# One pool of eight PSUM banks with a table of users, a first product ordered by operand, and four consecutive tokens per partition

## What was changed

- The eight PSUM banks become one pool. `BANK_ORDER` gives, for each step of TensorE that fills a bank, in the order of PE_ORDER, which bank it takes; it waits until that bank's last user has been read. Scores, `turn`, `values` and `fc2` take part in this too.
- In the first q and k product the passes are ordered by operand: hi x hi of both outputs waits only for the high parts, then lo weights x hi, then hi weights x lo.
- 15 dummy products instead of 19 at the start, and 2 instead of 5 between the first steps.
- x, adj and out are laid out with four consecutive tokens per partition (`(p t)` in place of `(t p)`): a partition's rows of x lie 2 KB together in each load of two tiles (before: separate rows of 1 KB) and its rows of adj 2 KB together (before: 512 B). Key columns are permuted to match, by a strided read where GpSimd makes the mask.
- PE_ORDER, ACT_ORDER, DVE_ORDER and POOL_ORDER are new lists of the same kinds of steps.

The diff, with the lists cut to their beginnings and TensorE's end ("..." marks what is left out):

```diff
@@ -28,112 +28,118 @@
...
-WARM_UP = 19
+WARM_UP = 15
...
+BANK_ORDER = [
+    0, 1, 2, 3, 4, 5, 6, 7, 0, 1, 3, 2, 5, 6, 7, 0, 1, 3, 2, 6, 4, 5, 1, 3, 0, 2, 7, 6, 4, 5,
...
 PE_ORDER = [
-    ('xT', 0, 0), ('warm', 0, 0), ('warm', 0, 0), ('warm', 0, 0), ('xT', 0, 1), ('warm', 0, 0),
-    ('warm', 0, 0), ('qk', 0, 0), ('qk', 0, 2), ('scores', 0, 0), ('qk', 0, 3), ('scores', 0, 1),
-    ('v', 0, 0), ('scores', 0, 2), ('turn', 0, 0), ('turn', 0, 1), ('xT', 1, 0), ('scores', 0, 3),
-    ('turn', 0, 2), ('v', 0, 1), ('scores', 0, 4), ('turn', 0, 3), ('xT', 1, 1), ('scores', 0, 5),
-    ('turn', 0, 4), ('turn', 0, 5), ('qk', 1, 0), ('scores', 0, 6), ('turn', 0, 6), ('turn', 0, 7),
...
-    ('fc1', 1, 7), ('next', 0, 3), ('fc2', 1, 4), ('fc2', 1, 5), ('fc2b', 1, 4), ('nextb', 0, 3),
-    ('fc2', 1, 6), ('fc2b', 1, 5), ('fc2', 1, 7), ('fc2b', 1, 6), ('fc2b', 1, 7), ('next', 1, 0),
-    ('next', 1, 1), ('next', 1, 2), ('nextb', 1, 0), ('nextb', 1, 1), ('nextb', 1, 2), ('next', 1, 3),
-    ('nextb', 1, 3),
+    ('xT', 0, 0), ('warm', 0, 0), ('xT', 0, 1), ('warm', 0, 0), ('qk', 0, 0), ('qk', 0, 2),
+    ('qk', 0, 3), ('scores', 0, 0), ('scores', 0, 1), ('scores', 0, 2), ('xT', 1, 0), ('v', 0, 0),
+    ('v', 0, 1), ('turn', 0, 0), ('xT', 1, 1), ('scores', 0, 3), ('scores', 0, 4), ('turn', 0, 1),
+    ('qk', 1, 0), ('turn', 0, 2), ('scores', 0, 5), ('turn', 0, 3), ('qk', 1, 1), ('turn', 0, 4),
+    ('turn', 0, 5), ('qk', 1, 2), ('turn', 0, 6), ('turn', 0, 7), ('scores', 0, 6), ('scores', 0, 7),
+    ('values', 0, 0), ('turn', 0, 8), ('scores', 1, 0), ('scores', 1, 1), ('values', 0, 1), ('turn', 0, 9),
...
+    ('fc2', 1, 5), ('fc2', 1, 6), ('fc2b', 1, 4), ('fc2', 1, 7), ('nextb', 0, 3), ('fc2b', 1, 5),
+    ('fc2b', 1, 6), ('fc2b', 1, 7), ('next', 1, 0), ('next', 1, 1), ('next', 1, 2), ('next', 1, 3),
+    ('nextb', 1, 0), ('nextb', 1, 1), ('nextb', 1, 2), ('nextb', 1, 3),
 ]
...
 DVE_ORDER = [
     ('stats1', 0, 0), ('stats1', 0, 1), ('normx', 0, 0), ('normx', 0, 1), ('wqkv', 0, 0), ('x', 0, 0),
-    ('wqkv', 0, 1), ('x', 0, 1), ('stats1', 1, 0), ('k', 0, 0), ('q', 0, 0), ('normx', 1, 0),
-    ('wqkv', 0, 2), ('mask', 0, 0), ('mask', 0, 1), ('stats1', 1, 1), ('invert', 0, 0), ('mask', 0, 2),
-    ('mask', 0, 3), ('invert', 0, 1), ('q', 0, 1), ('invert', 0, 2), ('k', 0, 1), ('invert', 0, 3),
...
+    ('wqkv', 0, 1), ('x', 0, 1), ('wqkv', 0, 2), ('stats1', 1, 0), ('k', 0, 0), ('q', 0, 0),
+    ('stats1', 1, 1), ('normx', 1, 0), ('k', 0, 1), ('mask', 0, 0), ('mask', 0, 1), ('mask', 0, 2),
+    ('invert', 0, 0), ('mask', 0, 3), ('mask', 0, 4), ('mask', 0, 5), ('normx', 1, 1), ('v', 0, 0),
+    ('invert', 0, 1), ('q', 0, 1), ('invert', 0, 2), ('x', 1, 0), ('x', 1, 1), ('invert', 0, 3),
...
@@ -154,7 +160,8 @@
     TILES = HEADS * QT
     ALL = BATCHES * TILES
     SCALE = DH ** -0.5
-    WORK_BANKS = 3
+    BANKS = 8
+    WARM_BANK = 7
     RING = 8
     HID_RING = 3
     W_PARTS = 4
@@ -250,12 +257,7 @@
         z_rows = [mask[:, 0].bitcast(F32).rearrange("p a b -> p (a b)").rearrange("p (t d) -> p t d", t=QT), n_rows]
         w_raw_sq = hid[:, :, :].rearrange("p a b -> p (a b)").rearrange("p (w c n) -> p w c n", w=3, c=DC)
 
-        score_ps = [bank(f"score_ps{i}") for i in range(2)]
-        pT_ps = [bank(f"pT_ps{i}") for i in range(2)]
-        o_ps = bank("o_ps")
-        work_ps = [bank(f"work_ps{i}") for i in range(WORK_BANKS)]
-
-        fc2_ps = [score_ps, pT_ps]
+        banks = [bank(f"bank{i}") for i in range(BANKS)]
 
 
         x_in = [[sem(f"x{b}_in{i}") for i in range(2)] for b in range(BATCHES)]
@@ -339,20 +341,44 @@
             return 2 * pair + r, t
 
 
-        TURNS = ("xT", "qk", "v", "shift", "wo", "yT", "nT", "attn", "fc1", "next")
-        WORK = [step for step in PE_ORDER if step[0] in TURNS]
-        WORK.insert(WORK.index(("qk", 0, 0)) + 1, ("qk", 0, 1))
+        TURNS = ("xT", "qk", "v", "shift", "turn", "values", "wo", "yT", "nT", "attn", "fc1", "next")
+        def takers(step):
+
+            kind, b, j = step
+            if kind == "scores":
+                return [("scores", b, 2 * j + r) for r in range(2)]
+            if step == ("qk", 0, 0):
+                return [("qk", 0, 0), ("qk", 0, 1)]
+            if kind in ("fc2", "fc2b"):
+                return [step] if j == 0 else []
+            return [step] if kind in TURNS else []
+
+        def lay_banks():
+
+            bank_at, before, last = {}, {}, {}
+            for taker, i in zip([taker for step in PE_ORDER for taker in takers(step)], BANK_ORDER, strict=True):
+                bank_at[taker], before[taker], last[i] = i, last.get(i), taker
+            return bank_at, before
+
+        bank_at, taken_before = lay_banks()
 
         def bank_of(kind, b, j):
-            return work_ps[WORK.index((kind, b, j)) % WORK_BANKS]
+            return banks[bank_at[kind, b, j]]
+
+        def fc2_bank(b, c):
+            return bank_of(("fc2", "fc2b")[c], b, 0)
 
 
         READ_BY = {"xT": (xT_lo_done, 2), "v": (v_lo_done, 2), "shift": (shift_made, 1),
                    "wo": (x1_done, 2), "yT": (yT_done, DC), "nT": (nT_lo_done, DC), "attn": (a_whole_done, DC),
-                   "fc1": (gelu_done, HC), "next": (z_done, QT)}
+                   "turn": (pT_lo_done, TILES), "values": (o_added, HEADS), "fc1": (gelu_done, HC), "next": (z_done, QT)}
 
         def bank_read(kind, b, j):
 
+            if kind == "scores":
+                return masked_done, at(TILES, b, j)
+            if kind in ("fc2", "fc2b"):
+                return y2_lo_done, at(DC, b, ("fc2", "fc2b").index(kind))
             if kind == "qk":
 
                 return (k_lo_done if j % 2 else q_lo_done), at(PAIRS, b, j // 2)
@@ -361,16 +387,16 @@
 
         def bank_free(kind, b, j):
 
-            before = WORK.index((kind, b, j)) - WORK_BANKS
-            return (bank_read(*WORK[before]),) if before >= 0 else ()
+            before = taken_before[kind, b, j]
+            return (bank_read(*before),) if before else ()
 
         block = ctx.enter_context(nc.Block())
 
         @block.sync
         def _(sp):
-            x_d = x.rearrange("b (t p) d -> b p t d", p=P)
-            adj_d = adj.rearrange("b (t p) k -> b p t k", p=P)
-            out_d = out.rearrange("b (t p) d -> b p t d", p=P)
+            x_d = x.rearrange("b (p t) d -> b p t d", t=QT)
+            adj_d = adj.rearrange("b (p t) k -> b p t k", t=QT)
+            out_d = out.rearrange("b (p t) d -> b p t d", t=QT)
             wqkv_d = w_qkv.rearrange("(c p) n -> p c n", p=P)
             def load_x(b):
                 for i in range(2):
@@ -461,7 +487,7 @@
 
             def keep_warm(b, j):
 
-                mm(o_ps[:], warm[:, 0:P], warm, start=True, stop=True)
+                mm(banks[WARM_BANK][:], warm[:, 0:P], warm, start=True, stop=True)
 
             def y_transposes(b, c):
                 transposes(take_bank("yT", b, c), normed, c, b, y_done, yT_ready)
@@ -485,13 +511,25 @@
             def first_qk_products():
 
                 ps = [take_bank("qk", 0, j) for j in range(2)]
-                pe.wait_ge(wqkv_lo_done, 1)
+
+                def passes(u, js, w, xT, opens=False, closes=False):
+                    half = slice(u * HALF * P, (u + 1) * HALF * P)
+                    for j in js:
+                        for c in range(DC):
+                            last = mm(ps[j][:, half], w[:, c, j * P:(j + 1) * P], xT[:, c, half],
+                                      start=(opens and c == 0), stop=(closes and c == DC - 1))
+                    return last
+
+                pe.wait_ge(wqkv_hi_done, 1)
                 for u in range(2):
-                    half = slice(u * HALF * P, (u + 1) * HALF * P)
+                    pe.wait_ge(xT_hi_done, at(2, 0, u))
+                    passes(u, (1, 0), wqkv_hi, xT_hi, opens=True)
+                    if u == 0:
+                        pe.wait_ge(wqkv_lo_done, 1)
+                    passes(u, (1, 0), wqkv_lo, xT_hi)
                     pe.wait_ge(xT_lo_done, at(2, 0, u))
                     for j in (1, 0):
-                        last = split_product(ps[j][:, half], both(wqkv_hi, wqkv_lo, lambda w, c: w[:, c, j * P:(j + 1) * P]),
-                                             both(xT_hi, xT_lo, lambda w, c: w[:, c, half]), DC)
+                        last = passes(u, (j,), wqkv_hi, xT_lo, closes=True)
                         if u == 1:
                             last.then_inc(first_qk_ready[j], 1)
 
@@ -521,23 +559,18 @@
 
                     pe.wait_ge(q_lo_done, at(PAIRS, b, pair))
                     pe.wait_ge(k_lo_done, at(PAIRS, b, pair))
-                if g >= 1:
-
-                    pe.wait_ge(masked_done, 2 * g)
+                ps = [take_bank("scores", b, 2 * m + r) for r in range(2)]
                 tile = slice(t * P, (t + 1) * P)
                 for i, (q, k) in enumerate(((q_hi, k_hi), (q_hi, k_lo), (q_lo, k_hi))):
                     for r in range(2):
                         rows = slice(DH * r, DH * (r + 1))
```

(73 more changed lines are left out.)

63 lines of the change are left out of this document (22 added, 41 removed), and 37 rows, old and new, of tables (ACT_ORDER, BANK_ORDER, DVE_ORDER, PE_ORDER).

## What the kernel has to compute

```python
h = layernorm(x)
q, k, v = heads(h @ Wq), heads(h @ Wk), heads(h @ Wv)          # 4 heads of 64
sim = where(adj, q @ k.T / 8, -max)                            # 512 x 512 per head
x = x + (softmax(sim) @ v) @ Wo + bo
n = layernorm_without_affine(x)
y = n * ln_g + ln_b
a = y @ attn_w.T + attn_b + n_in                               # n_in: the normalised rows that the FFN takes as its x
f = gelu(a @ fc1_w[e].T + fc1_b[e]) @ fc2_w[e].T + fc2_b[e]    # expert e of this core
out = x + gelu(f @ next_w.T + next_b)
```

## The kernel as it stood

| | before |
|---|---|
| time, median of 3 runs | 150.07 us (149.94 to 150.28) |
| the profiled execution's own time | 150.06 us |
| its span, slowest core (all cores) | 148.3 us (147.4 to 148.3) |
| TensorE matmul busy (PE) | 141.2 us, 95% |
| TensorE weight loads (PEld) | 110.5 us, 74% |
| VectorE busy (DVE) | 106.4 us, 72% |
| ScalarE busy (ACT) | 95.2 us, 64% |
| GpSimd busy (POOL) | 66.1 us, 45% |
| DMA | 6510 packets, 6.58 MB; 6242 packets under 2 KB |
| chain that ended last | PE 71%, DVE 12%, DMA 6%, issue 5%, ACT 3% |

### One profiled run, no edit

How to read it: one execution, slowest core, us unless ns; L and a number is a source line. 1 busy time by engine, 2 the same in 40 slices (tenths; PEclk the granted TensorE clock), 3 DMA queues, 4 the chain that set the end, 5 groups by cost and what they waited for, 6 DMA issues and landing times.

```text
span 148.3 us, 2444 instructions; the slowest of 8 cores (147.4 to 148.3 us)
## 1 busy us (share of the span) xinstructions
PE 141.2 (95%) x796; PEld 110.5 (74%) x796; DVE 106.4 (72%) x272; ACT 95.2 (64%) x190; POOL 66.1 (45%) x85
## 2 busy tenths in 40 slices
PE   6999989899999999997999999999999999999991
PEld 2368567568767667895788888898888888888891
DVE  0777989999989988999999737838867281305163
ACT  3063769997799788627697997571654594247151
POOL 3308059484996995528035999993500000000000
PEclk9999999999999999999999999999999999999998
DMA  4799380000000007300000000000000000101104
GB/s 139 170 267 288 56 256 0 0 0 2 0 7 0 0 2 174 109 4 0 0 0 0 4 0 0 0 2 2 4 0 0 0 0 4 35 0 35 35 11 166
DMA packets 6510, 6.58 MB, mean 44 GB/s; under 512 B 481, under 2 KB 6242, under 8 KB 6498
## 3 DMA queue, kind: packets, MB, share of 16 engines
q1 hardware_dynamic: 6498, 6.43, 15.4%
HBM read 5.38 MB, written 1.05 MB: 43 GB/s over the span
## 4 chain that ended last, share of the span: by engine, by line
PE 71%; DVE 12%; DMA 6%; issue 5%; ACT 3%; SPq 2%; DVEq 0%
PE work_ps L422 26%; PE pT_ps L598 7%; PE score_ps L598 7%; PE pT_ps L542 7%; DMA x_rows<-in_x 6%; PE o_ps L556 6%; PE score_ps L531 6%; PE o_ps L557 5%; PE work_ps L615 3%; PE work_ps L439 2%; DVE probs L905 2%; DVE stats L823 2%; PE work_ps L618 1%; ACT pT_hi L651 1%; DVE qk L813 1%
## 5 line engine op out<-in xcount | busy, mean ns | idle before, releaser
L1045 POOL TENSOR_SCALAR probs<-probs,inv_total 128x512 f32<-128x512 f32 x32 | 22.2, 705 | 19.1 <-DVE inv_total L913 19.1
L695 ACT ACTIVATE probs<-probs,shift 128x512 f32<-128x512 f32 x32 | 23.0, 720 | 1.8 <-DVE shift L905 1.7
L813 DVE TENSOR_TENSOR pT_lo<-pT_ps,pT_hi 128x512 fp32r<-128x512 f32 x32 | 21.1, 681 | 4.1 <-ACT pT_hi L651 3.9
L813 DVE TENSOR_TENSOR wqkv_split<-hid,qk 128x512 fp32r<-128x512 f32 x16 | 12.7, 800 | 13.1 <-ACT qk L651 13.0
L905 DVE CUSTOM_DVE_ANT_0 probs<-score_ps,mask 128x512 f32<-128x512 f32 x32 | 21.1, 681 | 1.4 <-POOL mask L1038 0.7
L651 ACT ACTIVATE pT_hi<-pT_ps 128x512 fp32r<-128x512 f32 x32 | 18.4, 594 | 5.7 <-PE pT_ps L542 5.6
L542 PEld LDWEIGHTS pT_ps<-ident,probs 128*128 128x128 f32 x128 | 14.1, 140 | 6.2 <-issue 3.8
L542 PE MATMUL pT_ps<-ident,probs 128*128 128x128 f32 x128 | 18.2, 278 | 0.5 <-DVE pT_lo L813 0.3
L531 PE MATMUL score_ps<-qk 64*128 64x512 f32 x96 | 15.4, 425 | 1.4 <-DVE shift L905 1.1
L766 ACT ACTIVATE hid<-work_ps,cols 128x512 f32<-128x512 f32 x16 | 11.0, 685 | 5.4 <-PE work_ps L422 5.0
L1013 POOL TENSOR_TENSOR rstd<-var_eps,minus_half 128x2 f32<-128x2 f32 x12 | 8.9, 756 | 12.2 <-DVE var_eps L833 8.0
(11 more groups left out here) (111 smaller groups left out, 327.5 us busy)
## 6 DMA issues: line engine op xcount, KB each, us to landing
w_raw<-in_w_fc SPq DMA_DIRECT2D x2, 1024.0 KB, 6.4
x_rows<-in_x SPq DMA_DIRECT2D x4, 256.0 KB, 5.5
w_raw<-in_w_qkv SPq DMA_DIRECT2D x3, 256.0 KB, 7.0
hid<-in_w_sq SPq DMA_DIRECT2D x1, 768.0 KB, 7.1
adj_words<-in_adj SPq DMA_DIRECT2D x2, 256.0 KB, 6.7
out<-mask SPq DMA_DIRECT2D x4, 128.0 KB, 1.8
out<-n_rows SPq DMA_DIRECT2D x4, 128.0 KB, 1.9
bo_rows<-in_b_o SPq DMA_DIRECT2D x1, 128.0 KB, 7.0
```

Source lines behind the costliest of these rows:

```text
L695: A(probs[:, i, :], probs[:, i, :], ACT.Exp, bias=shift[:, i:i + 1], scale=-1.0, accum_out=total[:, i:i + 1]).then_inc(exp_done, 1)
L813: V.tensor_tensor(dst, src, f32(hi), ALU.subtract).then_inc(done, 1)
L1045: G.tensor_scalar(probs[:, i, :], probs[:, i, :], inv_total[:, i:i + 1], 1.0, ALU.mult, ALU.mult).then_inc(probs_done["pool"], 1)
```

## On the chip

New time over old: 0.9721, so faster.

| | before | after |
|---|---|---|
| time, median | 150.0 us (149.77 to 150.28) | 146.0 us (145.51 to 146.09, and one run of 159.36) |
| ratio after/before, 95% interval | | 0.9721 [0.9689, 0.9754] |
| profiled execution, own time / span | 150.06 / 148.3 us | 145.51 / 143.8 us |
| PE / DVE busy | 141.2 / 106.4 us | 137.3 / 104.9 us |
| DMA packets (under 2 KB) | 6510 (6242) | 5230 (4194) |

What follows compares the result with a forecast made beforehand. TensorE was taken to bound the kernel nearly everywhere, sharing the limit with VectorE from 24 to 80 us. Head (1.0 to 1.3 us) and attention stage (about 0.9) gave about 2.1 us off 150.07: 148.0 us, between 146.3 and 149.9.

Steps and rivals of the forecast that it cites:

- the attention stage: Free choice of banks closes small TensorE gaps, VectorE's work staying the same and its spare time small: about 0.9 us.
- The head: Start of the kernel: fewer dummies and no wait for the low part start the first product sooner; 1.0 to 1.3 us kept.
- The layout: Loads at the head: longer runs per partition may bring the second batch's x a few tenths of a us forward.
- The end: From 80 us on, where TensorE is busy without a gap: nothing gained.
- The way to a slower kernel: Middle: VectorE serves four more transposed tiles late, TensorE stands about 2 us more than the head gave; about 151 us; slower 0.14.

## Review

### Why the prediction had the direction right and the size wrong

**The main cause.** VectorE limits the attention stage, up to about 64 us, and the new lists leave it less idle and put less work ahead of the last result that TensorE waits for there, the low part of the second batch's v. That result is ready at 63.57 us instead of 68.60: 2.39 us by less idle time and 2.61 us by less work. That VectorE is the limit is shown by adding to it: three extra VectorE operations of together 2.04 us made the kernel after 1.1 to 2.1 us longer on the three cores whose clock stayed full (1.9 us by the ratios to before, where five cores also lost time to a lower clock).

The lists do this only with the pool. They issue score steps ahead of the masks of the pair before (11 of 15 steps; none of the first five after the opening one did so in the kernel before), which needs more than two score banks at a time. With two score banks, and three score steps one to three places later, the new lists took 180.4 us. With all eight banks open but the score steps moved back into step with the masks, VectorE waited 6.5 us for scores and the span rose from 143.4 to 151.0 us. The pool without the new lists gave a ratio of 0.9994 [0.9952, 1.0036]. The gain is thus of lists and pool together: the lists carry it and the pool allows it.

**The step that failed: the attention stage was sized at 0.9 us.** The prediction took VectorE's spare time from two windows, 0.40 us in 24 to 40 and 0.90 us in 60 to 80, and held its work fixed. Both were wrong. The window between them, 40 to 60 us of the kernel before, had VectorE busy for 18.18 of 20 us (the third busy time), and it was not counted:

```profile
40.00:60.00 20.00, 19.69 (x120) 14.36 (x118) 18.18 (x50) 17.54 (x41) 16.31 (x21) 1.00 0.17 44
```

The whole stage had 3.83 us of idle time and keeps 1.57. Little of this was idle time for scores (0.18 us in the kernel before, although TensorE's score steps did wait for masks there): VectorE waits 0.85 us less for ScalarE ahead of the attention output, 0.67 us less for GpSimd's mask of the second batch, 0.54 us less ahead of one mask for something that the trace does not name, and 0.48 us less for ScalarE and TensorE elsewhere; one wait of 0.32 us is new.

And VectorE's work ahead of v's low part was not fixed: from 13.5 us on it fell from 51.26 to 48.65 us. Two of the low parts of transposed tiles, together 1.26 us, now stand behind it in the list, where VectorE has room, and one low part of the weights, 0.60 us, now comes before 13.5 us. The rest, about 0.8 us, lies in the same instructions: 28 masks add 0.39 us less to the busy time and the four additions of output halves 0.19 us less. With fewer pauses more of them start while the one ahead still ends (masks of 0.69 us start 0.61 us apart in a row). From v's low part to the last matmul both kernels take 76.1 to 76.2 us. The term was about 5.0 us, 0.3 of it from the head, where 0.9 was forecast.

How much each of the new lists gave for itself was not tried and stays open.

**The head, forecast at 1.0 to 1.3 us kept, gave nothing that can be told.** The prediction had the first product start about 1.6 us sooner, and it starts 1.3 us sooner, at 8.87 instead of 10.16 us, with 15 dummies. But with the old dummies and the old first product put back on the new lists, the kernel took 145.79 us, no slower than with the new head. The first product came 1.26 us later and the first `fc1` product 0.33 us later. VectorE takes the rest back: with either head its statistics of the second batch's x start at about 12 us (12.03 and 12.15), soon after the first half of that x has landed (11.6 and 11.7), and from 13.5 to 75 us it has only 1.57 and 1.64 us of idle time. The prediction named that landing, at 12.16 us, and still counted most of the saving.

**The layout was forecast to bring x a few tenths sooner, and nothing came of it.** Packets fell from 6510 to 5230. The first half of the second batch's x lands at 11.6 us, where the kernel before has 11.3 and the new kernel with the old layout 11.8; single cores differ by over 1 us, so this shows neither way. With the old layout put back the span is 143.3 us against 143.4.

**The end was forecast unchanged, and cost 0.75 us.** From the last matmul to the end the kernel takes 3.77 us instead of 3.02; with the old layout put back it is 3.43, so the layout accounts for 0.34 us. The last four closings of the final product now follow each other without openings between. That this makes the rest of the tail was not tried alone.

**The way to a slower kernel did not occur.** The prediction's rival was that VectorE would serve the four more transposed tiles ahead of the first `fc1` product late, and end at about 151 us. The four tiles do stand there, 31 instead of 27, and that product still starts at 76.59 us instead of 79.95.

The Trainium skill, in "Perfetto Trace Analysis", section "Optimizing Tensor Performance", says that independent matmul groups should rotate through different PSUM banks, so that the reading of one overlaps the next. The runs with the new lists agree: with the score steps in step, keeping the scores to two banks cost 5.3 us of span, a part of it by the clock. By that rule the pool alone would have helped as well; with the old lists it gave a ratio of 0.9994, and the measurement decides: here more banks helped only with lists that use them.

### What to carry to other kernels

When two engines share a stage, add up the idle time of the slower one over the whole stage, and look at what work stands ahead of its last wait that matters: both idle time and movable work are gain, and two windows of a page are not enough. Ask of each idle stretch what ended it: the wait that TensorE shows (for masks) was not what VectorE, the limit, was waiting for. Test a resource change such as more banks with the old order as well: it can be necessary and worth nothing alone. A saving at the head is only as good as the next thing that lands or the next engine that is full.
